# The last batch's scores in two-bank halves, its shared up products moved behind them, and a new order of stages

## What was changed

The lists ORDER and ENDING are replaced. In the last batch, each S and each Q stage is split into two stages, a and b, of two banks each, on TensorE, VectorE and ScalarE. The shared up products no longer use the handed-around banks and no longer go through a copy by ScalarE: they write the four banks of `quad`, ScalarE takes Silu and VectorE the product straight from there, and they wait for the last exponential. Two of them stand behind the last V stage, six behind the last position product. The kept rows that they read are loaded in one go at the end of the loop's loads.

```diff
 ENDING (last batch, before):
-... T.V6/6 L.S1/7 L.S2/7 L.up0/7 L.S3/7 L.P0/7 T.V7/6 T.add1/6
-T.cT/7 T.Z1/6 L.S4/7 T.A1/6 R.acc/5 L.up1/7 L.S5/7 L.up2/7 R.stats/6 L.S6/7 L.up3/7 R.norm/6 L.S7/7 L.M0/7 ...
-... L.V6/7 L.V7/7 L.turn0/7
-L.slots0/7 L.gates0/7 L.up4/7 L.pos0/7 L.places0/7 L.turn1/7 L.sigmoid1/7 L.hot1/7 L.gates1/7 L.pos1/7 L.slots1/7
- L.up5/7 L.up6/7 L.places1/7 L.up7/7
 ENDING (last batch, after):
+... T.sum1b/6 L.S0a/7 L.S0b/7 T.add0/6 T.V6/6 L.S1a/7 L.S1b/7 L.S2a/7 L.S2b/7 L.S3a/7
+L.S3b/7 T.V7/6 L.P0/7 F.keys/7 L.S4a/7 L.S4b/7 L.M0/7 T.Z1/6 L.Q0a/7 L.Q0b/7 T.sum1c/6 F.next/7 T.A1/6 L.S5a/7 L.S5b/7 L.Q1a/7 L.Q1b/7
+T.cT/7 T.add1/6 R.stats/6 L.S6a/7 R.norm/6 L.S6b/7 L.S7a/7 R.turnA/6 R.turnB/6 L.S7b/7 R.gates/6 R.x0/5 R.x1/5 L.P1/7 ...
+L.A0/7 R.x0/6 ... L.V5/7 L.norm0/7 L.A1/7 R.x1/6 L.sigmoid0/7 R.x2/6 L.add1/7 L.Q7a/7
+L.Q7b/7 L.stats1/7 L.V6/7 L.hot0/7 L.V7/7 L.up0/7 L.up1/7 L.norm1/7 L.turn0/7 R.x3/6 L.gates0/7 L.slots0/7 L.rows0/7 L.places0/7 L.pos0/7
+R.acc/6 L.rows1/7 L.sigmoid1/7 L.turn1/7 L.gates1/7 L.hot1/7 L.pos1/7 L.up2/7 L.up3/7 L.up4/7 L.up5/7 L.up6/7 L.up7/7 L.slots1/7 L.places1/7
 ...
+        def last_scores(n, h):
+            g, m = n // KC, n % KC
+
+            def stage(b):
...
+                open_quad(f"L.S{n}{'ab'[h]}", b)
+                for q in range(2 * h, 2 * h + 2):
+                    r = slice(q * HD, (q + 1) * HD)
+                    ins = mm(quad[:, q, :], qry[b % 2][r, g, m * P:(m + 1) * P], key[b % 2][r, g, :], start=True, stop=True)
+                ins.then_inc(W["s_mm"], 1)
...
+        def last_maxima(n, h):
+            g, m = n // KC, n % KC
+
+            def stage(b):
+                dve.wait_ge(W["s_mm"], 8 * b + 2 * n + h + 1)
+                if m == 0:
+                    dve.wait_ge(W["nmp_ok"], 2 * b + g - 1)
+                V.tensor_reduce(nmx[g][:, m, 2 * h:2 * h + 2], quad[:, 2 * h:2 * h + 2, :], axis=AX.X, op=ALU.max, negate=True).then_inc(W["mx_ok"], 1)
...
         def last_exps(n, h):
...
-                act.wait_ge(W["st_mm"], 8 * b + n + 1)
-                A(probs[n % NP][:, :, :], quad[:, :, :], ACT.Exp, scale=SCALE1).then_inc(W["exp_ok"], 1)
+                act.wait_ge(W["st_mm"], 8 * b + 2 * n + h + 1)
+                A(probs[n % NP][:, 2 * h:2 * h + 2, :], quad[:, 2 * h:2 * h + 2, :], ACT.Exp, scale=SCALE1).then_inc(W["exp_ok"], 1)
...
         def shared_up(c):
             def stage(b):
                 if c == 0:
-                    pe.wait_ge(W["nr_in"], 16 * (LB - 1))
-                if c == LB - 1:
-                    pe.wait_ge(W["nr_last"], 16)
+                    pe.wait_ge(W["nr_in"], 16 * LB)
+                    pe.wait_ge(W["exp_ok"], 8 * b + 16)
                 if c == LB:
                     pe.wait_ge(W["x4T_ok"], 2 * b + 2)
-                by_features(open_bank(f"L.up{c}", b), wsu, normRT if c == LB else nrT[c], 0).then_inc(W["su_mm"], 1)
+                since(pe, W["shT_ok"], c - G + 1)
+                by_features(quad[:, c % G, :], wsu, normRT if c == LB else nrT[c], 0).then_inc(W["su_mm"], 1)
...
         for b in range(NB):
-            act.wait_ge(W["raw_ok"], b + 1)
-            A(shT[:, b, :], raw[b][:, S:2 * S], ACT.Silu).then_inc(W["es_ok"], 1)
+            act.wait_ge(W["su_mm"], b + 1)
+            A(shT[:, b, :], quad[:, b % G, S:2 * S], ACT.Silu).then_inc(W["es_ok"], 1)
```

More of the change, by code:

```diff
@@ L431 @@
 ORDER = [(u.split("+")[0], int(u.split("+")[1])) for u in """
[L432 to L437, removed]
+F.keys+0 T.V4+2 F.out0+0 T.S0+1 T.sum1b+2 F.out1+0 F.stats+0 F.norm+0 T.sum1c+2 T.V5+2 T.V6+2 T.S1+1 T.add0+2 T.add1+2 F.gateA+0 F.turnA+0
+F.turnB+0 T.V7+2 T.S2+1 T.Z1+2 R.acc+2 T.A1+2 F.gateB+0 R.keep+2 T.S3+1 R.x1+3 T.P0+1 R.stats+2 F.x1a+0 T.S4+1 T.M0+1 F.x1b+0 T.Q0+1
+R.turnA+2 R.x2+3 R.norm+2 F.stats2+0 R.turnB+2 T.Q1+1 R.gates+2 F.norm2+0 F.next+0 F.turn2A+0 R.x3+3 F.turn2B+0 T.S5+1 T.V0+1 T.V1+1
+F.logits+0 T.S6+1 F.upA+0 F.best+0 T.S7+1 F.upB+0 T.Q2+1 T.M1+1 T.P1+1 F.weight+0 R.sigmoid+2 R.hot+2 F.expert0+0 T.Q3+1 T.cT+0 F.expert1+0
+R.slots+2 T.Q4+1 R.places+2 T.sum0a+1 R.pos+2 F.down0+0 T.Q5+1 F.down1+0 T.sum0b+1 T.sum0c+1 T.Q6+1 T.V2+1 R.x0+2 T.Z0+1 F.stats3+0 T.V3+1
+T.Q7+1 T.sum1a+1 F.norm3+0 T.A0+1
 """.split()]
@@ L440 @@
 ENDING = [(u.split("/")[0], int(u.split("/")[1])) for u in """
[L441 to L456, removed]
@@ L457 @@
-L.slots0/7 L.gates0/7 L.up4/7 L.pos0/7 L.places0/7 L.turn1/7 L.sigmoid1/7 L.hot1/7 L.gates1/7 L.pos1/7 L.slots1/7
- L.up5/7 L.up6/7 L.places1/7 L.up7/7
+F.keys/6 T.V4/4 F.out0/6 T.S0/5 T.sum1b/4 F.out1/6 F.stats/6 F.norm/6 T.sum1c/4 T.V5/4 T.V6/4 T.S1/5 T.add0/4 T.add1/4 F.gateA/6 F.turnA/6
+F.turnB/6 T.V7/4 T.S2/5 T.Z1/4 R.acc/4 T.A1/4 F.gateB/6 R.keep/4 T.S3/5 R.x1/3 T.P0/5 R.stats/4 F.x1a/6 T.S4/5 T.M0/5 F.x1b/6 T.Q0/5
+R.turnA/4 R.x2/3 R.norm/4 F.stats2/6 R.turnB/4 T.Q1/5 R.gates/4 F.norm2/6 F.next/6 F.turn2A/6 R.x3/3 F.turn2B/6 T.S5/5 T.V0/5 T.V1/5
@@ new lines @@
+F.logits/6 T.S6/5 F.upA/6 F.best/6 T.S7/5 F.upB/6 T.Q2/5 T.M1/5 T.P1/5 F.weight/6 R.sigmoid/4 R.hot/4 F.expert0/6 T.Q3/5 F.expert1/6
+R.slots/4 T.Q4/5 R.places/4 T.sum0a/5 R.pos/4 F.down0/6 T.Q5/5 F.down1/6 T.sum0b/5 T.sum0c/5 T.Q6/5 T.V2/5 T.Z0/5 F.stats3/6 T.V3/5 T.Q7/5
+T.sum1a/5 F.norm3/6 T.A0/5 F.out0/7 T.V4/5 T.S0/6 T.sum1b/5 F.stats/7 F.out1/7 T.sum1c/5 T.cT/6 T.V5/5 T.V6/5 F.norm/7 T.add0/5 T.add1/5
+T.S1/6 F.gateA/7 F.turnA/7 T.V7/5 T.S2/6 R.x0/4 T.Z1/5 F.turnB/7 T.A1/5 T.S3/6 F.gateB/7 T.P0/6 T.S4/6 R.x1/4 R.stats/5 F.x1a/7 T.S5/6
@@ new lines @@
+T.M0/6 F.x1b/7 T.Q0/6 R.norm/5 R.turnA/5 F.stats2/7 R.x2/4 R.turnB/5 T.sum0a/6 T.Q1/6 T.V0/6 R.acc/5 F.norm2/7 R.gates/5 F.turn2A/7
+R.sigmoid/5 F.turn2B/7 T.S6/6 T.V1/6 F.logits/7 F.best/7 R.x3/4 F.weight/7 F.expert0/7 T.S7/6 F.expert1/7 T.Q2/6 R.keep/5 T.sum0b/6 F.upA/7
+T.P1/6 T.M1/6 T.Q3/6 R.hot/5 R.slots/5 R.places/5 F.upB/7 R.pos/5 T.Q4/6 F.down0/7 T.Q5/6 F.down1/7 T.sum0c/6 T.V2/6 T.Q6/6 T.Z0/6 T.V3/6
+T.Q7/6 F.stats3/7 T.sum1a/6 T.V4/6 T.V5/6 F.norm3/7 T.A0/6 T.sum1b/6 L.S0a/7 L.S0b/7 T.add0/6 T.V6/6 L.S1a/7 L.S1b/7 L.S2a/7 L.S2b/7 L.S3a/7
@@ new lines @@
+L.S3b/7 T.V7/6 L.P0/7 F.keys/7 L.S4a/7 L.S4b/7 L.M0/7 T.Z1/6 L.Q0a/7 L.Q0b/7 T.sum1c/6 F.next/7 T.A1/6 L.S5a/7 L.S5b/7 L.Q1a/7 L.Q1b/7
+T.cT/7 T.add1/6 R.stats/6 L.S6a/7 R.norm/6 L.S6b/7 L.S7a/7 R.turnA/6 R.turnB/6 L.S7b/7 R.gates/6 R.x0/5 R.x1/5 L.P1/7 R.sigmoid/6 R.x2/5
+R.hot/6 L.Q2a/7 L.M1/7 L.V0/7 L.Q2b/7 L.Q3a/7 R.keep/6 L.V1/7 R.slots/6 R.x3/5 L.Q3b/7 R.pos/6 R.places/6 L.V2/7 L.Q4a/7 L.Q4b/7 L.V3/7
+L.A0/7 R.x0/6 L.Q5a/7 L.Q5b/7 L.V4/7 L.Q6a/7 L.add0/7 L.stats0/7 L.Q6b/7 L.V5/7 L.norm0/7 L.A1/7 R.x1/6 L.sigmoid0/7 R.x2/6 L.add1/7 L.Q7a/7
@@ L474 @@
     "L.pos0": ("pos_ok", 1, 1), "L.pos1": ("pos_ok", 1, 2),
-} | {f"L.up{c}": ("raw_ok", 0, c + 1) for c in range(NB)}
-QUADS = {f"{p}.{u}{n}": (s, n + 1) for u, s in (("S", "mx_ok"), ("Q", "exp_ok")) for n in range(8) for p in "TL"}
+}
+QUADS = {f"T.{u}{n}": ((0, 1), s, 8, n + 1) for u, s in (("S", "mx_ok"), ("Q", "exp_ok")) for n in range(8)}
+QUADS |= {f"L.{u}{n}{'ab'[h]}": ((h,), s, 8, 2 * n + h + 1) for u, s in (("S", "mx_ok"), ("Q", "exp_ok")) for n in range(8) for h in range(2)}
 def schedule():
@@ L504, in quad_holders @@
 def quad_holders():
-    held, waits = ("zT_ok", 1), {}
+    held, waits = [("zT_ok", 1), ("zT_ok", 1)], {}
     for name, b in SCHEDULE:
         if name in QUADS:
-            waits[name, b] = held
-            s, k = QUADS[name]
-            held = (s, 8 * b + k)
+            halves, s, per, k = QUADS[name]
+            waits[name, b] = sorted({held[h] for h in halves if held[h]})
+            for h in halves:
+                held[h] = (s, per * b + k)
     return waits
@@ L576, in main_loop @@
     normRT = sb("r_normT", [P, KC, S])
-    raw = [t[:, 0:2, :].rearrange("p k s -> p (k s)") for t in nrT + [normRT]]
     stR, mvR, vepsR, rstdR = sb("r_st", [P, T, 6]), sb("r_mv", [P, T, 2]), sb("r_veps", [P, T]), sb("r_rstd", [P, T])
@@ L614, in main_loop @@
             "r_var", "r_rstd_ok", "x4n_ok", "m_ok", "pos_ok", "route_ok", "shT_ok",
-            "yT_ok", "x2T_ok", "uT_ok", "egap_ok", "mrow_ok", "exp_ok", "kept_ok", "x4T_ok", "eg_ok", "raw_ok", "es_ok",
+            "yT_ok", "x2T_ok", "uT_ok", "egap_ok", "mrow_ok", "exp_ok", "kept_ok", "x4T_ok", "eg_ok", "es_ok",
             "zero_ok",
-            "nr_kept", "nr_in", "nr_last", "x_in", "xnT_in", "val_in", "cT_in", "key_in0", "key_in1", "accst0", "accst1", "xscat0", "xscat1", "xs_zero", "y_zero"):
+            "nr_kept", "nr_in", "x_in", "xnT_in", "val_in", "cT_in", "key_in0", "key_in1", "accst0", "accst1", "xscat0", "xscat1", "xs_zero", "y_zero"):
         W[name] = sem("b_" + name)
@@ L658, in r_keep @@
             sp.dma_start(nrT_d[b, :, :].rearrange("p (k s) -> p k s", k=KC), normRT[:, :, :]).then_inc(W["nr_kept"], 16)
[L660 to L667, removed]
+        steps({"F.keys": f_keys, "T.cT": t_values, "F.next": f_next, "R.acc": r_acc, "R.keep": r_keep})
         sp.wait_ge(W["nr_kept"], 16 * LB)
```

(64 more changed lines are left out.)

## What the kernel has to compute

```python
qk = jnp.einsum('bdm,bdn->bmn', qh, kh) * scale      # second attention: scores
sm = jax.nn.softmax(qk, axis=-1)
ret = jnp.einsum('bmn,bcn->bcm', sm, vh)
...
su = x_flat @ w_shared_up                            # shared part
y_s, g_s = jnp.split(su, 2, axis=-1)
shared = jax.nn.silu(g_s) * y_s @ w_shared_down
scores = jax.nn.sigmoid(x_flat @ w_gate)
_, topk_idx = jax.lax.top_k(scores, TOPK)            # 6 of 64 experts
...
x_disp = jnp.zeros((E, CAP, C), x.dtype).at[flat_e, pos].set(x_flat[token_ids], mode='drop')
up = jnp.einsum('ecd,edh->ech', x_disp, w_up)
g_r, v_r = jnp.split(up, 2, axis=-1)
h_r = jax.nn.silu(g_r) * v_r
out_r = jnp.einsum('ech,ehd->ecd', h_r, w_down)
```

## Where the time went without the edit

| | |
|---|---|
| time, median of 3 runs | 1128.76 us |
| the profiled execution: its own time | 1131.75 us |
| the profiled execution: its span | 1129.9 us |
| TensorE (PE) busy | 1037.9 us, 92% |
| VectorE (DVE) busy | 673.0 us, 60% |
| GpSimd (POOL) busy | 485.0 us, 43% |
| ScalarE (ACT) busy | 322.9 us, 29% |
| 430 to 530 us: PE busy, granted clock | 96.14 us, 1.00 |
| 700 to 730 us: PE and DVE busy, granted clock | 28.21 and 21.96 us, 1.00 |
| 760 to 790 us: PE busy, granted clock | 18.65 us, 0.67 |
| share of PE in the chain that ended last | 76% |

### Its profile

How to read it: one execution, slowest core, us unless ns; L and a number is a source line. 1 busy time by engine, 2 the same in 40 slices (tenths; PEclk the granted TensorE clock), 3 DMA queues, 4 the chain that set the end, 5 groups by cost and what they waited for, 6 DMA issues and landing times.

```text
span 1129.9 us, 16279 instructions
## 1 busy us (share of the span) xinstructions
PE 1037.9 (92%) x6110; PEld 570.9 (51%) x6110; DVE 673.0 (60%) x1290; ACT 322.9 (29%) x446; POOL 485.0 (43%) x468
## 2 busy tenths in 40 slices
PE   7987889999999999999998998976999999998686
PEld 6975544454554454554544543435555555554232
DVE  3332453768878878787788656673444444443466
ACT  3420023223224133322232321432333333333121
POOL 1100013623755655666647447354254444446000
PEclk9997999999999999999999999986999999999799
DMA  5893069579572490580511305536899999983898
GB/s 210 300 395 114 0 216 382 195 279 363 210 269 103 161 340 7 198 308 25 208 51 54 119 21 195 216 126 262 278 372 347 369 368 341 377 297 145 334 409 320
DMA packets 93785, 262.28 MB, mean 232 GB/s; under 512 B 10623, under 2 KB 10751, under 8 KB 92944
## 3 DMA queue, kind: packets, MB, share of 16 engines
q1 hardware_dynamic: 43920, 146.18, 35.5%
q10 hardware_dynamic: 31872, 63.97, 15.3%
q0 software_dynamic: 17920, 51.15, 11.7%
HBM read 129.91 MB, written 139.72 MB: 239 GB/s over the span
## 4 chain that ended last, share of the span: by engine, by line
PE 76%; DMA 7%; POOL 5%; DVE 5%; issue 3%; ACT 2%; SPq 1%; POOLq 0%; ACTq 0%; DVEq 0%
PE banks L1191 18%; PE banks L1199 12%; PE banks L1681 11%; PE banks L1667 6%; PE banks L1692 6%; DMA e_eo<-y_d 6%; PE banks L1289 5%; PE banks L1329 5%; PE banks L1347 3%; POOL t_psum L708 3%; PE banks L1213 2%; ACT t_probs L796 2%; DVE t_nmx L1001 2%; POOL xs_d L720 2%; PE banks L1185 1%
## 5 line engine op out<-in xcount | busy, mean ns | idle before, releaser
L1536 POOL DMA_INDIRECT y_d<-e_eo,e_ids x128 | 124.5, 973 | 145.7 <-DVE e_eo L1617 115.9
L1001 DVE TENSOR_REDUCE t_nmx<-banks 128x4 f32<-128x2048 f32 x64 | 146.4, 2287 | 46.8 <-PE banks L1289 46.6
L708 POOL TENSOR_TENSOR t_psum<-t_psum,t_probs 128x512 f32<-128x512 f32 x112 | 140.2, 1285 | 68.0 <-ACT t_probs L796 66.3
L796 ACT ACTIVATE t_probs<-banks 128x2048 f32<-128x2048 f32 x56 | 105.1, 1878 | 142.8 <-PE banks L1332 138.9
L720 POOL DMA_INDIRECT xs_d<-r_norm,r_xaddr x96 | 97.0, 1011 | 26.6 <-issue 25.9
L680 POOL TENSOR_TENSOR f_rstd<-f_veps,mhalf 128x2 f32<-128x2 f32 x24 | 16.9, 704 | 203.8 <-DVE f_veps L902 203.8
L1289 PE MATMUL banks<-b_key,b_qry 32*128 32x512 f32 x512 | 73.0, 640 | 18.3 <-DVE t_nmx L1001 14.3
L1329 PE MATMUL banks<-b_qry,b_key 32*128 32x512 f32 x512 | 73.0, 639 | 9.9 <-ACT t_probs L796 7.4
L1667 PE MATMUL banks<-ident,e_xg 128*128 128x128 f32 x512 | 72.5, 286 | 7.6 <-DMA e_xg<-xs_d 7.4
L708 POOL TENSOR_TENSOR t_psum<-t_probs,t_probs 128x512 f32<-128x512 f32 x56 | 71.5, 1313 | 7.0 <-ACT t_probs L796 6.5
L1667 PEld LDWEIGHTS banks<-ident,e_xg 128*128 128x128 f32 x512 | 56.6, 144 | 32.5 <-issue 31.0
(11 more groups left out here) (217 smaller groups left out, 1644.5 us busy)
## 6 DMA issues: line engine op xcount, KB each, us to landing
xs_d<-zero ACTq DMA_DIRECT2D x32, 1056.0 KB, 9.8
e_xg<-xs_d SPq DMA_DIRECT2D x32, 1056.0 KB, 9.1
y_d<-zero ACTq DMA_DIRECT2D x24, 1024.0 KB, 11.0
e_xg<-y_d SPq DMA_DIRECT2D x16, 768.0 KB, 15.0
e_eo<-y_d SPq DMA_DIRECT2D x16, 768.0 KB, 14.5
wo<-in_wud SPq DMA_DIRECT2D x8, 768.0 KB, 6.4
wupT<-in_wud SPq DMA_DIRECT2D x8, 768.0 KB, 6.7
wdnT<-in_wud SPq DMA_DIRECT2D x8, 768.0 KB, 6.7
```

The costliest lines, as they stand in the source:

```text
L708: ins = g_.tensor_tensor(psum0[:, q, :], first[:, q, :], probs[s % NP][:, q, :], ALU.add)
L796: A(probs[s % NP][:, :, :], quad[:, :, :], ACT.Exp, scale=SCALE1).then_inc(W["exp_ok"], 1)
L1001: V.tensor_reduce(nmx[g][:, m, :], quad[:, :, :], axis=AX.X, op=ALU.max, negate=True).then_inc(W["mx_ok"], 1)
L1536: g_.indirect_dma_start(out=y_d, out_offset=bass.IndirectOffsetOnAxis(ap=ids[:, HC * p + n:HC * p + n + 1], axis=0), in_=eo[u][:, n, :], i ...
```

## Expected

The prediction took TensorE to bound the loop and VectorE to pace the last batch's halved scores. Its terms, -3 - 6 - 1 + 7.4 + 4 - 2, came to about 0 to -1 us, giving 1127 us, range 1114 to 1139.

## Timing with the edit

Run time went up by 0.98%.

The changed kernel took 1141.92 us, the median of 10 runs (1138.94 to 1144.99), against 1129.79 us for the kernel before: 12.1 us more, by ratio 1.0098 with a 95% interval of 1.0079 to 1.0116. The profiled execution took 1139.86 us with a span of 1138.0 us, 8.1 us over the span before, so the trace shows some two thirds of the loss. (The medians are 12.1 us apart, which is 1.07%; the ratio, 0.98%, comes to 11.1 us.

A forecast was written before the change was run, and what follows sets the result against it.

The forecast's parts named there:

- The loop would win 3 us: Loop: TensorE bounds it, its two commonest waits sum to 21 us, so a new order wins only 3 us.
- The scores would win 6 us: Last batch's score stages: with halves VectorE sets the pace, 21 us in place of 27, 6 us won.
- the exponentials 1 us: Last batch's exponential stages: some 0.2 us of wait goes per stage, 1 us won.
- The two products ahead of turn0: Last batch's routing: two up products ahead of turn0 move the chain up to pos1 by 2 x 3.7 = 7.4 us.
- The six products behind the last position product would cost 4 us: Behind pos1: six up products take 22 to perhaps 25 us where 20.6 us passed before, 4 us lost.
- 2 would return: Experts: about 2 us come back, as they no longer start after a 7.41 us wait at a low clock.
- The strongest way to a slower end: Last batch: TensorE's clock falls, six products at half rate delay the experts another 15 us, 1143 us; no chance of its own.
- its own sum: Whole kernel: -3 - 6 - 1 + 7.4 + 4 - 2, given as about 0 to -1 us.

The follow-up runs named there:

- the first filler: Five extra 128x256 products with unused results behind each of the last batch's eight score stages, against the changed kernel: 1146.12 us, ratio 1.0154.

## Review

### Why the prediction was wrong

The forecast was 1127 us, no change; the kernel took 1141.92 us, 12.1 us more than before. The main cause is that the shared up products went where they delay the last batch's routing and the experts (last V stage to experts 47.0 us instead of 37.9), and that nothing was won for it among the scores: TensorE's clock was at the lower level for much of them, and the stretch from the first score stage to the last V stage took 64.5 us instead of 64.3. With the eight products put back, and everything else kept, the kernel took 1135.83 us, 6.1 us less (4.0 by the ratios). A second cause, by the ratios as large, is in the loop: its new order alone costs 4.1 us (1133.87 us; 4.9 by the ratio). Point by point:

- **The loop would win 3 us. This step failed.** Reading TensorE's 21 us of waits told that little could be won, but not what a unit moved on another engine can lose. In the trace of the changed kernel three iterations ran in 77.7 us instead of 78.5, and more was lost in the one ahead of them: GpSimd's first three row sends stand 28 us earlier, wait 9.84 us for the zero fill, and hold the reciprocal root behind them for 3.3 us; VectorE's first instruction on the queries then took 5.14 us, where their median is 1.49. TensorE waited 4.66 us and the iteration took 85.4 us. With these sends alone moved back the iteration took 78.8 us and the kernel 1138.77 us, 3 us less. The 3 us of win were not seen: with the sends moved back an iteration took 78.4 us on average, 0.1 less than before. The Trainium skill says in "TensorE: Matmul & The Clock Gate", section "Architectural detail: the array is 16× 32×32, not 1× 128×128", that ScalarE's and VectorE's queues are strictly first in, first out, and so is GpSimd's for each of its cores; by that rule, the trace agrees: the root, whose input was ready at 278.84 us and needed no send, ran at 282.16 us, 0.02 us behind the third send.
- **The scores would win 6 us and the exponentials 1 us. This step failed, and it is the one that the rest hung on.** The mechanism was right at the start: six half maxima ran in 7.25 us with no wait, and the score stages came every 2.45 us instead of every 4.7. But a score stage was counted as if TensorE took 1.14 us for it whatever stood around it. From 691 to 699 and from 705 to 726 us the granted clock was 0.57 and 0.51, the lower of the two levels (1.2 and 2.4 GHz) for most of it, and the products there took up to twice as long (a score stage 2.1 us, the gates 3.67 instead of 2.00).

  The waits ahead of the fall were short, 0.55, 0.19 and 0.19 us. Before, with an up product behind four of the eight score stages, the clock was 0.90 up to 700 us, behind waits of 2.15 and 2.41 us, and 1.00 from 700 to 730. For the whole stretch it was 0.79, 0.75 and 0.77 in the three traces with halves and nothing between them, 0.95 with halves and the up products put back, and 0.97 in both traces with whole stages; over all runs the mean clock of the kernel was 0.959 to 0.965 after, 0.965 to 0.974 with the products put back and 0.969 to 0.978 before.

  With two unused products behind each stage, and the clock at 1.00, the stretch took 58.1 us: the 6 us were there to be had. With the same instructions in another run the clock fell at 707 us and it took 69.3 us. So the lower clock is what ate the win; that the missing products bring it on is what the traces suggest, and filler did not always keep it off. Of the exponentials' 1 us a part came: the last four of these stages took 15.0 us instead of 15.4, without the waits of 0.2 us. (The 27 us that the sum took for six score stages were 26.1 in the trace, 691.82 to 717.90 us, which would have made the win 5.)

  The Trainium skill, same page, section "A second HAM failure mode: psum-queue depth-cycling", tells of a kernel whose TensorE idled briefly and often between groups of products as it cycled through PSUM banks, and whose clock swung between the levels. By that section, the trace agrees as to the pattern: two banks handed back and forth, waits of 0.2 to 0.6 us, the lower level two stages on. What followed was no swing: from 705 to 726 us the lower level held while TensorE never idled (21.00 of 21.00 us busy), and that the short waits are the cause no run here shows.
- **The two products ahead of turn0, the transposes that open the last batch's routing, would cost 7.4 us. Right, a little less.** From the end of the last V stage to the end of the position product it was 17.2 us before and 23.3 after: 6.1 us. With these two alone moved into TensorE's waits behind gates0 and gates1, two products of the routing, the kernel took 1136.15 us, 5.8 less (4 by the ratios).
- **The six products behind the last position product would cost 4 us, and 2 would return. Right.** From there to the experts' first transpose it was 20.6 us before and 23.6 after, 3.0 more; from the experts on the kernel after is 2.1 us shorter, as they no longer start after a wait.
- **The strongest way to a slower end, 1143 us by a falling clock, had the size and half of the cause.** It put the price on the six products behind the routing chain. They took 23.6 us, 1.3 more than six times 3.72; the clock took its share among the scores. The prediction named the fall, and then summed the scores as if it could not happen. Its chance of 0.17 was for a time over 1% slower, and the ratio came out at that border (1.0098).

The sum in the profiled executions: 0.9 us ahead of the scores, 0.2 among them, 6.1 and 3.0 behind them, -2.1 in the experts, 8.1 us in all, which is the difference of the spans (1138.0 and 1129.9). The start of this trace is 2.4 us earlier than that of the trace before, by the first F.out; without that the loop's part is 3.3 us, near the 4.1 us of the run with the loop's order alone, and 1.9 us of it are the two weighted products that moved from behind the first score stage to ahead of it.

The forecast of 1127 us is also 1 us below its own sum (1128.76 less 0.6). What stays open: what exactly makes the clock fall in one run and not in the next with the same instructions, and so how much the medians owe to it; and why VectorE's one instruction took 5.14 us. The halves and the new order among the scores cost 2.0 us by the run with the up products put back (1135.83 against 1133.87 us), within what the intervals leave open; they were not run apart.

### What to carry to other kernels

- Work of TensorE that fills waits in a phase paced by another engine may not be free to take away: price what is left at the lower clock as well as at the upper, and let the difference be the width of the range. Here that was 58.1 against 69.3 us for one list of instructions.
- Filler belongs into the waits of a serial chain, never ahead of it: two products of 3.6 us each cost 4 to 5.8 us more ahead of the last batch's routing than in its waits of 4 to 5 us.
- When a list of stages is reordered, look on every engine's queue for waits that come once, at the start (a fill, a first load): an average over the loop does not show them, and the period of each iteration does (85.4 us once, 77.7 us behind it).

### What the runs showed of the hardware that was not expected

- The clock can fall with TensorE waiting no longer than 0.55 us at a time, while products that use 32 of 128 rows run in between, and stay at the lower level for 20 us in which TensorE is busy throughout (21.00 of 21.00 us busy at 0.51).
- The fall is not the same from run to run: with identical instructions among the scores and the same times to 0.04 us up to 705.8 us, one run kept 1.00 for the next 28 us and the other had 0.57; ten runs of one kernel spread from 1128.22 us (mean clock 0.980) to 1140.26 us (0.967).
- A VectorE instruction of 1.49 us (the median of 16) took 5.14 us in one iteration, beside four GpSimd sums of 4.92 us in all; it did so in every trace with the early sends, and with these moved it took 1.49 us again, though four GpSimd sums ran beside it there too (283.82 to 289.15 us).
- A 128x256 product in f32 stands as two instructions in the trace and took 0.49 us in a row of five (2.43 us), which is why the first filler was twice as long as meant.
- Seven loads of 512 KB, issued from 720.92 us on behind four of 768 KB, held their reader until 750.02 us.
